# A Swin block on one core: seven neighbouring pixels in a partition, in place of seven rows of one column

**Trace summary.** One profiled execution on the slowest core, in us unless ns is written; L12 is line 12 of the kernel. 1 busy time (PEld: TensorE's weight loads), 2 busy tenths in 40 slices (PEclk: granted clock), 3 DMA queues, 4 the chain that ended last, 5 costly groups with the idle time before them and its releaser, 6 DMA issues.

```text
span 4786.7 us, 226385 instructions
## 1 busy us (share of the span) xinstructions
PE 4554.9 (95%) x97193; PEld 3402.4 (71%) x97193; DVE 3889.8 (81%) x8804; ACT 3007.2 (63%) x4390; POOL 2350.6 (49%) x2336
## 2 busy tenths in 40 slices
PE   3999999999999999999999999999999999999999
PEld 0777767777777777777777777777777777677777
DVE  2888878888788888888888888888887888888886
ACT  0666666666666666666666666666666666666665
POOL 1454545545545544544544554554554554454454
PEclk9999999999999999999999999999999999999999
DMA  2000000000000000000000000000000000000000
GB/s 52 15 26 25 23 27 27 23 27 27 23 27 27 24 27 24 26 27 23 27 24 27 27 23 27 27 23 27 27 23 27 25 25 25 25 27 25 25 27 26
DMA packets 224767, 124.16 MB, mean 26 GB/s; under 512 B 19066, under 2 KB 223242, under 8 KB 223370
## 3 DMA queue, kind: packets, MB, share of 16 engines
q1 hardware_dynamic: 219634, 107.88, 7.9%
q10 hardware_dynamic: 4106, 1.17, 0.1%
HBM read 57.31 MB, written 51.69 MB: 23 GB/s over the span
## 4 chain that ended last, share of the span: by engine, by line
PE 95%; issue 3%; ACTq 1%; DVE 0%; POOL 0%; DMA 0%; ACT 0%; DVEq 0%; POOLq 0%
PE GB L855 18%; PE GB L847 16%; PE AT L811 8%; PE GB L756 8%; PE PV L829 8%; PE PV L823 7%; PE GB L766 5%; PE GB L749 5%; PE AT L788 5%; PE GB L838 5%; PE AT L799 4%; PE AT L807 3%; PE PV L773 2%; ACTq L443 1%; PE AT L737 0%
## 5 line engine op out<-in xcount | busy, mean ns | idle before, releaser
L404 POOL TENSOR_TENSOR rstd<-vareps,minus_half 112x7 f32<-112x7 f32 x259 | 389.3, 1503 | 2340.4 <-DVE vareps L603 2340.4
L407 POOL TENSOR_SCALAR xn<-X,moments,rstd 112x128 f32<-112x128 f32 x1813 | 1416.9, 797 | 54.9 <-POOL rstd L404 54.9
L492 ACT ACTIVATE probs<-probs 113x784 f32<-113x784 f32 x1024 | 878.5, 858 | 816.8 <-DVE probs L610 805.6
L610 DVE TENSOR_TENSOR probs<-AT,bias 113x784 f32<-113x784 f32 x1024 | 949.2, 969 | 317.2 <-PE AT L811 317.2
L619 DVE TENSOR_REDUCE mneg<-AT 113x16 bf16<-113x784 f32 x1028 | 952.7, 969 | 196.6 <-PE AT L799 163.3
L855 PE MATMUL GB<-w,gT 128*112 128x128 f32 x7280 | 858.4, 275 | 8.9 <-issue 0.4
L855 PEld LDWEIGHTS GB<-w,gT 128*112 128x112 f32 x7280 | 808.6, 177 | 48.9 <-ACT hT L457 26.2
L847 PE MATMUL GB<-h2T,w 128*128 128x448 f32 (+1 forms) x2080 | 777.2, 517 | 0.9 <-ACT h2T L462 0.9
L634 DVE RECIPROCAL inv<-PV 128x196 f32<-128x196 f32 x513 | 704.4, 1373 | 1.0 <-PE PV L829 1.0
L499 ACT ACTIVATE gT<-GB,bias 128x448 f32<-128x448 f32 (+1 forms) x1040 | 579.6, 587 | 87.4 <-PE GB L847 66.2
L481 ACT COPY vb<-GB 49x512 f32<-49x512 f32 x516 | 299.4, 580 | 455.8 <-PE GB L766 449.7
(11 more groups left out here) (63 smaller groups left out, 4927.2 us busy)
## 6 DMA issues: line engine op xcount, KB each, us to landing
X<-in_x SPq DMA_DIRECT2D x262, 112.0 KB
out_dram<-X SPq DMA_DIRECT2D x256, 112.0 KB
X<-in_x SPq DMA_DIRECT2D x262, 84.0 KB
out_dram<-X SPq DMA_DIRECT2D x256, 84.0 KB
first_hot<-k_hot SPq DMA_DIRECT2D x2, 1200.5 KB
vb<-k_hot SPq DMA_DIRECT2D x2, 384.5 KB
w<-in_L_conv_fc_w ACTq DMA_DIRECT2D x2, 256.0 KB
bias_scratch<-vb SPq DMA_DIRECT2D x2, 150.1 KB, 2.8
```

What stands on the lines that cost most here:

```text
L407: last = pool.tensor_scalar(dst[:, t, :], src[:, t, :], moments[i][:, t, 0:1], rstd[i][:, t:t + 1], ALU.subtract, ALU.mult)
L492: nc.scalar.activation(tile, tile, ACT.Exp).then_inc(probs_ready, 1)
L610: dve.tensor_tensor(probs[g % 2][0:ROWS_USED, strips, cols].rearrange("p r (w c) -> p r w c", c=PAIR), AT[0:ROWS_USED, strips, cols].rearr ...
```

**Timings so far.**

- time, 3 runs: 4785.09 us median, 4780.84 to 4791.86
- profiled execution: 4788.49 us, span 4786.7 us
- TensorE matmul / weight load: 4554.9 us (95%) / 3402.4 us (71%)
- VectorE, ScalarE, GpSimd: 3889.8 (81%), 3007.2 (63%), 2350.6 us (49%)
- DMA: 224767 packets, 124.16 MB; queue of `X` and `out`: 219634 packets, 7.9% of 16 engines' span
- chain that ended last: PE 95%, issue 3%, ACTq 1%
- granted TensorE clock: 0.988

**Computes.**

```python
B, H, W, C = (32, 56, 56, 128); WS, SS, NH = (7, 3, 16); N = WS * WS
shortcut = x
h = _layernorm(x, norm1_g, norm1_b)
h = jnp.roll(h, shift=(-SS, -SS), axis=(1, 2))                 # shifted windows
hw = h.reshape(B, H // WS, WS, W // WS, WS, C).transpose(0, 1, 3, 2, 4, 5).reshape(-1, N, C)
qkv = hw @ qkv_w + qkv_b
...
attn = softmax(q @ k * SCALE + bias + MASK)                    # 49 x 49, 16 heads of 8
ow = (attn @ v) ... @ proj_w + proj_b
h = jnp.roll(<windows back to an image>, shift=(SS, SS), axis=(1, 2))
x = shortcut + h
m = _layernorm(xt, norm2_g, norm2_b)
m = jax.nn.gelu(m @ fc1_w + fc1_b, approximate=False) @ fc2_w + fc2_b
return (xt + m).reshape(B, H, W, C)
```

**Patch.** A partition now holds seven neighbouring pixels of one row: 2 images x 7 rows x 8 pieces of a row = 112 partitions. A load or store is one block of whole rows, 3,584 contiguous bytes to a partition. For three of the seven pixels the window starts in the next piece of the row; a second permutation matrix covers those. On the way back, `oT` has 8 spare columns in front, a single copy fills the wrapped ones, and the projection reads it from column 7 or 8.

```diff
+WIDE = IMG // WS
-OTW = TOK + 4
...
-                perm[img * IMG + (WS * ww + j + SHIFT) % IMG, (ww * 2 + img) * WS + j] = 1
+                perm[0, (img * WS + i) * WIDE + xx, (xx * 2 + img) * WS + i] = 1
+                perm[1, (img * WS + i) * WIDE + xx, ((xx - 1) % WIDE * 2 + img) * WS + i] = 1
...
-        oT = [sb(f"oT{i}", [128, WS, OTW]) for i in range(2)]
+        oT = [sb(f"oT{i}", [128, WS, WIDE + TOK]) for i in range(2)]
...
-            (perm[:], k_perm), (ident[:], k_ident), ...
+            (perm[0][:], k_perm[0]), (perm[1][:], k_perm[1]), (ident[:], k_ident), ...
-        xr = x.rearrange("b r c k -> c (b r) k")
-        outr = out.rearrange("b r c k -> c (b r) k")
+        xr = x.rearrange("b r c k -> (b r) (c k)")
+        outr = out.rearrange("b r c k -> (b r) (c k)")
+        def row_blocks(tile, dram, row, i, n, img):
+            first = (img * WS + i) * WIDE
+            return (tile[first:first + n * WIDE].rearrange("p j k -> p (j k)"),
+                    dram[bass.ds(in_range(row + IMG * img, n), n)].rearrange("r (w f) -> (r w) f", w=WIDE))
         def load(sp, rows, j):
-                    sp.dma_start(X[j][IMG * img:IMG * img + IMG, t:t + n, :],
-                                 xr[:, bass.ds(in_range(row + IMG * img, n), n), :]).then_inc(x_in[j], 16)
+                    tile, dram = row_blocks(X[j % BUFS], xr, row, i, n, img)
+                    sp.dma_start(tile, dram).then_inc(x_in[j % BUFS], 16)
...
             def norm1_out(s, key, half):
-                dst = hT[:].rearrange("p (w i j) -> p i w j", i=WS, j=WS)[:, t:t + n]
-                src = bank[:, 0:n * TOK].rearrange("p (i w j) -> p i w j", i=n, j=WS)
+                dst = hT[:].rearrange("p (w j) -> p j w", j=WS)[:, t:t + n]
+                src = bank[:, 0:n * TOK].rearrange("p (j w) -> p j w", j=n)
...
             def heads_out(g, unit, group, o):
-                    left = IMG * img + SHIFT + 2 * WS * g
-                    dst = o[:, :, left:left + 2 * WS].rearrange("p i (w j) -> p w i j", w=2)
+                    dst = o[:, :, WIDE:].rearrange("p j (m i w) -> p m w i j", m=2, i=WS)[:, img, 2 * g:2 * g + 2]
                     last = dve.tensor_tensor(dst, pv[:, img], per[:, img], ALU.mult)
...
-                dve.tensor_copy(o[:, :, 0:SHIFT], o[:, :, IMG:IMG + SHIFT]).then_inc(edge_moved, 1)
-                dve.wait_ge(edge_moved, unit + 1)
-                dve.tensor_copy(o[:, :, IMG:IMG + SHIFT], o[:, :, TOK:TOK + SHIFT]).then_inc(heads_done, 1)
+                last = o[:].rearrange("p j (r w) -> p j r w", w=WIDE)[:, WS - SHIFT:WS, :, WIDE - 1]
+                dve.tensor_copy(last[:, :, 0:2 * WS], last[:, :, 1:]).then_inc(heads_done, 1)
...
-            def turn(s, key, name, src, order):
+            def turn_windows(s, key):
                     for i in range(HALVES[half]):
                         last = nc.tensor.transpose(bank[:, i * TOK:(i + 1) * TOK],
-                                                   src[:, half * HALVES[0] + i, :], order[:])
+                                                   xn1[:, slot_of(half * HALVES[0] + i), :], perm[half][:])
...
             def project_heads(s, key, odd):
-                        last = mm(bank[0:TOK, i * C:(i + 1) * C], oT[odd][:, half * HALVES[0] + i, 0:TOK], wproj[:],
+                        j = (half * HALVES[0] + i - SHIFT) % WS
+                        first = WIDE - (j >= WS - SHIFT)
+                        last = mm(bank[0:TOK, i * C:(i + 1) * C], oT[odd][:, j, first:first + TOK], wproj[:],
```

More of the change, by code:

```diff
@@ L64, in shape_constants @@
     k = {}
[L65 to L68, removed]
-                perm[img * IMG + (WS * ww + j + SHIFT) % IMG, (ww * 2 + img) * WS + j] = 1
+    perm = np.zeros((2, TOK, TOK), np.float32)
+    for img in range(2):
+        for i in range(WS):
+            for xx in range(WIDE):
+                perm[0, (img * WS + i) * WIDE + xx, (xx * 2 + img) * WS + i] = 1
+                perm[1, (img * WS + i) * WIDE + xx, ((xx - 1) % WIDE * 2 + img) * WS + i] = 1
     k["k_perm"] = perm
@@ L139, in swin_program @@
     LAST = NS * UG
-    STORED = 80
+    MOVED = 4 * 16
+    STORED = MOVED + 16
     with ExitStack() as ctx:
@@ L150, in sem @@
             return ctx.enter_context(nc.semaphore(name))
-        perm, ident = sb("perm", [TOK, TOK]), sb("ident", [TOK, TOK])
+        perm, ident = [sb(f"perm{i}", [TOK, TOK]) for i in range(2)], sb("ident", [TOK, TOK])
         rows16, turn16 = sb("rows16", [128, HALF], BF16), sb("turn16", [128, PAIR], BF16)
@@ L219, in swin_program @@
         den_inverted = sem("den_inverted")
-        heads_written, edge_moved = sem("heads_written"), sem("edge_moved")
+        heads_written = sem("heads_written")
         stats_done = [sem(f"stats_done{i}") for i in range(2)]
@@ L274, in swin_program @@
         weight_loads = [
-            (perm[:], k_perm), (ident[:], k_ident), (rows16[:], k_rows16), (turn16[:], k_turn16),
+            (perm[0][:], k_perm[0]), (perm[1][:], k_perm[1]), (ident[:], k_ident), (rows16[:], k_rows16), (turn16[:], k_turn16),
             (spread[:], k_spread), (select[:], k_select),
@@ L304, in addresses @@
             return {j: [(sp.snap(row), t, n) for row, t, n in rows_of(s, j)] for j in units}
+        def row_blocks(tile, dram, row, i, n, img):
+            first = (img * WS + i) * WIDE
+            return (tile[first:first + n * WIDE].rearrange("p j k -> p (j k)"),
+                    dram[bass.ds(in_range(row + IMG * img, n), n)].rearrange("r (w f) -> (r w) f", w=WIDE))
         def load(sp, rows, j):
-            j %= BUFS
-            for row, t, n in rows:
+            for row, i, n in rows:
                 for img in range(2):
-                    sp.dma_start(X[j][IMG * img:IMG * img + IMG, t:t + n, :],
-                                 xr[:, bass.ds(in_range(row + IMG * img, n), n), :]).then_inc(x_in[j], 16)
+                    tile, dram = row_blocks(X[j % BUFS], xr, row, i, n, img)
+                    sp.dma_start(tile, dram).then_inc(x_in[j % BUFS], 16)
         def store(sp, rows, j):
-            j %= BUFS
-            for row, t, n in rows:
+            for row, i, n in rows:
                 for img in range(2):
-                    sp.dma_start(outr[:, bass.ds(in_range(row + IMG * img, n), n), :],
-                                 X2[j][IMG * img:IMG * img + IMG, t:t + n, :]).then_inc(y_out[j], 16)
+                    tile, dram = row_blocks(X2[j % BUFS], outr, row, i, n, img)
+                    sp.dma_start(dram, tile).then_inc(y_out[j % BUFS], 16)
         def hot(order, part):
@@ L392, in _ @@
             for j in range(BUFS):
-                sp.wait_ge(y_out[j], STORED + 128 * NS)
-                sp.wait_ge(x_in[j], 64 * (2 * NS + 1 if j < BUFS - 1 else 2 * NS))
+                sp.wait_ge(y_out[j], STORED + 2 * MOVED * NS)
+                sp.wait_ge(x_in[j], MOVED * (2 * NS + 1 if j < BUFS - 1 else 2 * NS))
         @block.gpsimd
@@ L673, in mlp_out @@
                                   X2[buffer][:, t:t + n, :], ALU.add).then_inc(free, 1)
-            dve.wait_ge(x_in[0], 64)
+            dve.wait_ge(x_in[0], MOVED)
             layernorm_stats(0, X[0], 1)
-            dve.wait_ge(x_in[1], 64)
+            dve.wait_ge(x_in[1], MOVED)
             dve.wait_ge(normed[0], 1)
@@ L698, in _ @@
                         if g == 1:
-                            residual(s, (j,), past, u4 + (j - 1), s * 128 + (STORED + 64 * ((j - 1) // BUFS)))
+                            residual(s, (j,), past, u4 + (j - 1), s * (2 * MOVED) + (STORED + MOVED * ((j - 1) // BUFS)))
                         maxima((g + 2) % GROUPS, group + 2)
                         if g == 0:
-                            dve.wait_ge(x_in[nxt], s * 128 + 64 * (1 + (j + 2) // BUFS))
+                            dve.wait_ge(x_in[nxt], s * (2 * MOVED) + MOVED * (1 + (j + 2) // BUFS))
                             layernorm_stats(0, X[nxt], u4 + (j + 3))
@@ L714, in _ @@
             heads_out(3, NS * UNITS, LAST, oT[1])
-            residual(0, ("back", 1), 3, NS * UNITS - 1, STORED + 64 * (2 * NS - 1))
+            residual(0, ("back", 1), 3, NS * UNITS - 1, STORED + MOVED * (2 * NS - 1))
             layernorm_stats(1, X2[3], NS * UNITS + 1)
@@ L742, in _, with slot_of, turn_rows @@
             mm(PV[0:TOK, 0:C], bv_wide[:], wproj[:], start=True, stop=True).then_inc(bv_projected, 1)
-            def turn(s, key, name, src, order):
+            def slot_of(j):
+                return (j + SHIFT) % WS
+            def turn_windows(s, key):
                 for half, x in enumerate("ab"):
-                    bank, full = wait_bank(pe, s, (*key, name + x))
+                    bank, full = wait_bank(pe, s, (*key[:-1], key[-1] + x))
                     for i in range(HALVES[half]):
                         last = nc.tensor.transpose(bank[:, i * TOK:(i + 1) * TOK],
-                                                   src[:, half * HALVES[0] + i, :], order[:])
```

(18 more changed lines are left out.)

**After the run.** Slower: a run takes 1.3% more time than it did.

| | before | after |
|---|---|---|
| time | 4788.48 us median of 4 runs (4780.84 to 4792.03) | 4846.97 us median of 4 runs (4843.00 to 4854.09) |
| ratio | | 1.0126, 95% interval 1.0114 to 1.0138 |
| profiled execution, span | 4788.49 us, 4786.7 us | 4854.09 us, 4852.3 us |

What follows compares the result with a forecast made beforehand. The prediction took TensorE to bound the kernel, with 95% of the chain of waits. Its terms summed as 4785 + 1 - 3 - 1 - 1 = 4781 us, range 4760 to 4806; chances 0.27 faster, 0.53 no change, 0.20 slower.

Steps and rivals of the forecast that it cites:

- TensorE bounds the loop, and its own work stays the same: Loop: the chain of waits is 95% TensorE; its seven transposes and seven projections a unit keep counts and shapes, no change.
- The eviction into `hT` would change by plus or minus 25 ns: ScalarE's write of `hT`, now stepping by seven words: patterns are cheap, plus or minus 25 ns, about 0 to 3 us in all.
- There was no reserve behind that write: ScalarE's write of `hT`: the second layer's weight load already waits 26.2 us for it in total, over about 112 units.
- the strongest way to a slower kernel: Strided `hT` writes take 0.1 us more each, second layer waits for two: 26 us, so 4811 us; chance of slower 0.20.
- The product into `oT` could double and still fit: VectorE's product, now writing with a long stride: even doubled, 0.25 us each more, it fits ahead of the maxima.
- The copy that goes was off the path: VectorE: one edge copy of 175 ns and its gap go, about 0.3 us a unit, 38 us off the path: 0.
- Larger packets would bring 3 us at the start, 1 at the end and 1 at the restarts: DMA packets seven times larger: start minus 3 us, last store minus 1, loop's restarts minus 1, 0 in the loop.

**Why the prediction missed.**

The main cause of the 58 us is one instruction of ScalarE: the eviction that applies norm 1's scale and bias and writes `hT`. With the new layout it writes with a step of seven words, and it takes 1161 and 922 ns (448 and 336 elements) in place of 761 and 641. With that write alone put into the kernel before, the kernel took 4856.42 us, 1.0133 of before. With that write alone put back in the changed kernel, it took 4800.12 us, 1.001 of the 4793.44 us of before beside it (1.000 to 1.002).

**TensorE bounds the loop, and its own work stays the same.** Right: 97,193 matmuls, each group within a few ns of before.

**The eviction into `hT` would change by plus or minus 25 ns, since a write with a four-dimensional pattern took 701 ns where a plain one took 676.** This is the step that failed. The pattern of before wrote runs of seven neighbouring words. It showed what the number of dimensions costs and nothing of what a step between single words costs. The write grew by 400 and 281 ns, 0.89 and 0.84 ns an element. By the Trainium skill, page "Advanced Engine Details and Errata", section "Memory Cachelines", SBUF has lines of 16 bytes and needs two hits in a line for full speed. The runs agree: a step of two words (8 bytes) took 764 and 653 ns, one of four words (16 bytes) 1161 and 924 ns, the same as seven.

**There was no reserve behind that write.** Right in the main, and it was the reason given for the strongest way to a slower kernel, 4811 us: the weight load of the second layer already waited for the write. The mechanism came about nearly as described, through PSUM banks that this eviction must have read, but at two places and not at the second layer (fc2) alone. TensorE's waits after were 39.1 us ahead of the second norm's transposes and 25.4 us ahead of fc2; together 64.5 us, or 0.50 us for each of 128 units. The two evictions, which overlap a little, grew by 0.59 us a unit from end to end (1.29 to 1.88 us). The size supposed for this way was short: 0.1 us a write where 0.40 and 0.28 us were measured, so 26 us where 58 came. The forecast itself took 0 to 3 us, and its range ended at 4806 us. Strictly there was a small reserve: with the same words written in runs of three or four, the pair took 1.36 us, and those 0.07 us, 9 us in 128 units, didn't show in the time (4798.23 us beside 4797.61). With only the 448-element half slow the pair took 1.55 us, and the kernel lost 22 us (15 to 32) where 128 x 0.26 is 33. About 0.1 us of reserve a unit is an estimate from these kernels.

**The product into `oT` could double and still fit.** Right. It went from 254 to 343 ns, eight times a unit 89 ns more, which is more than the missing copy had saved (one copy of 211 ns in place of two of 176). With the `hT` write put back and this product left slow, at most 0.2% was lost, and with the `hT` write in the other order nothing that shows.

**The copy that goes was off the path.** No gain from it showed, but no run took it away alone, and the slower product took back more than it gave.

**Larger packets would bring 3 us at the start, 1 at the end and 1 at the restarts.** Wrong, but small. The packets of that queue fell from 219,634 to 45,586, yet they took 8.3% of the engines' time where it was 7.9%. The first matmul of the set-up began at 52.16 us in place of 51.51, with one more matrix to load ahead of it, and the last residual of VectorE is followed by 3.8 us to the end of the span in both kernels. At the 15 restarts of the loop the scores and the turned maxima of TensorE stood for 64.0 us in sum before, 62.1 us after, and 67.3 us with the eviction in the other order, so no gain stands out. The best that the layout reached here, with the eviction visiting the same words in the other order, was 4798.23 us beside 4797.61 us of before: no difference.

What stays open is how TensorE's two waits share the loss. With only the 448-element half slow, the wait for that half read 34.8 us in the profile, more than the 22 us lost.

**What to carry to other kernels.**

When a layout change turns an engine's output into single words with a step of 16 bytes or more, price that write anew; the number of dimensions of the old pattern says nothing of it. Try the loop order in which SBUF gets runs of neighbouring words and the step falls on the PSUM side: here that was a change of two lines, and it gave back the 58 us, to within 0.1%. And where a bottleneck engine already waits, even only in its weight loads, for a short instruction of another, a slower instruction there goes for the most part into the time: here TensorE waited 0.50 us a unit for evictions that took 0.59 us longer.

**What the runs showed of the hardware.**

- ScalarE's write of float32 to SBUF: a step of 1 word within runs of seven, 761 ns for 448 elements; step 2, 764; step 4, 1161; step 7, 1161. The cost sets in above 8 bytes, is whole at 16 and doesn't grow from there to 28; a step of three words was not tried, so lines of 16 bytes and a bare limit on the step are not told apart. The excess is 0.89 ns an element. For 336 elements: 641, 653, 924 and 922 ns, and 596 ns written contiguously behind a slow first half.
- VectorE's product showed about the same excess when its innermost step on `oT` became 120 words: (343 - 254) / 98 = 0.91 ns an element. The read of PSUM was the same in both. No run tried other steps there.
- ScalarE's eviction with an innermost step of 112 words on the read of PSUM and the write in runs of four or three words took 34 ns more on 448 elements and 48 ns more on 336; the two parts were not separated.
- Packets seven times larger moved the same 107.88 MB in no less engine time: 8.3 to 8.6% of 16 engines' span in the six kernels with them, 7.8 and 7.9% in the two without.
